# Expert gate rows of a fused attention, mixture-of-experts, recurrence and feed-forward kernel: broadcast through DRAM in place of a TensorE product and a ScalarE copy

**Profiler page.** One profiled execution on the slowest core, in us unless ns is written; L12 is line 12 of the kernel. 1 busy time (PEld: TensorE's weight loads), 2 busy tenths in 40 slices (PEclk: granted clock), 3 DMA queues, 4 the chain that ended last, 5 costly groups with the idle time before them and its releaser, 6 DMA issues.

```text
span 830.2 us, 11482 instructions
## 1 busy us (share of the span) xinstructions
PE 771.1 (93%) x3556; PEld 587.7 (71%) x3556; DVE 626.0 (75%) x1220; ACT 501.2 (60%) x799; POOL 492.2 (59%) x503
## 2 busy tenths in 40 slices
PE   4999799797869999999999999999999999999996
PEld 3778676676547777767777778767877777776775
DVE  4687767699569967896789679877987797777553
ACT  3778445543854575468546754775477457767763
POOL 0059678578947766887685347534754464366343
PEclk9999697889989999999999999999999999999999
DMA  4044342610320120011002100300030000000000
GB/s 139 15 123 144 96 121 74 187 58 1 89 65 26 35 56 1 1 49 54 1 1 78 51 0 1 77 26 0 0 76 26 0 0 13 1 1 8 6 13 13
DMA packets 37903, 35.79 MB, mean 43 GB/s; under 512 B 1633, under 2 KB 30817, under 8 KB 37857
## 3 DMA queue, kind: packets, MB, share of 16 engines
q1 hardware_dynamic: 37856, 35.22, 15.0%
HBM read 21.85 MB, written 13.37 MB: 42 GB/s over the span
## 4 chain that ended last, share of the span: by engine, by line
PE 64%; DVE 15%; POOL 9%; issue 6%; ACT 5%; DMA 1%; DVEq 0%; ACTq 0%; SPq 0%; POOLq 0%
PE bank L444 64%; POOL fbl L1318 3%; POOL acc L1326 3%; DVE fbl L1765 1%; DVE sexp L1575 1%; DVE spread L1567 1%; DVE fbh L1767 1%; POOL tmp L1260 1%; DVE m L1622 1%; POOL tpm L1263 1%; DVE yg L1585 1%; DVE apm L1443 1%; DVE x L1558 1%; DVE pk L1411 1%; DMA conv<-in_conv 1%
## 5 line engine op out<-in xcount | busy, mean ns | idle before, releaser
L1318 POOL TENSOR_TENSOR fbl<-hf,fbh 128x512 fp32r<-128x512 f32 x64 | 82.7, 1292 | 72.7 <-DVE fbh L1767 72.7
L1103 ACT ACTIVATE hf<-bank 128x512 f32<-128x512 f32 x64 | 38.3, 599 | 119.0 <-PE bank L444 111.5
L1260 POOL TENSOR_TENSOR tmp<-apm,tpm 128x31 f32<-128x31 f32 (+15 forms) x124 | 76.3, 615 | 55.4 <-DVE apm L1443 40.6
L1326 POOL TENSOR_TENSOR acc<-acc,yg 128x512 f32<-128x512 f32 x48 | 72.7, 1514 | 20.7 <-DVE yg L1585 20.7
L1263 POOL TENSOR_TENSOR tpm<-tpm,tmp 128x31 f32<-128x31 f32 (+15 forms) x124 | 76.7, 619 | 9.7
L1357 POOL TENSOR_TENSOR fbl<-hf,fbh 128x512 fp32r<-128x512 f32 x28 | 37.0, 1325 | 72.5 <-DVE fbh L1820 72.5
L1765 DVE TENSOR_TENSOR fbl<-hf,fbh 128x512 fp32r<-128x512 f32 x64 | 59.1, 923 | 18.8 <-ACT fbh L1109 18.7
L1767 DVE CAST fbh<-hf 128x512 fp32r<-128x512 f32 x64 | 63.3, 990 | 6.9 <-ACT hf L1114 6.8
L444 PE MATMUL bank<-fal,wfh 128*128 128x512 f32 x160 | 67.6, 423 | 0.0
L444 PE MATMUL bank<-fbl,wmh 128*128 128x512 f32 x128 | 58.6, 458 | 6.6 <-POOL fbl L1318 2.9
L444 PE MATMUL bank<-fah,wfh 128*128 128x512 f32 x160 | 62.5, 391 | 0.0
(11 more groups left out here) (244 smaller groups left out, 2243.1 us busy)
## 6 DMA issues: line engine op xcount, KB each, us to landing
pk<-pack SPq DMA_DIRECT2D x7, 1280.0 KB, 7.2
pack<-pk SPq DMA_DIRECT2D x5, 1280.0 KB, 7.3
ws<-in_wf SPq DMA_DIRECT2D x11, 256.0 KB, 3.0
pack<-pk SPq DMA_DIRECT2D x4, 640.0 KB, 4.6
xs<-in_xh SPq DMA_DIRECT2D x8, 262.0 KB, 2.7
xt<-in_xh SPq DMA_DIRECT2D x8, 262.0 KB, 2.9
ws<-in_wm SPq DMA_DIRECT2D x8, 256.0 KB, 3.5
tt<-ttp SPq DMA_DIRECT2D x4, 512.0 KB, 4.9
```

What stands on the lines that cost most here:

```text
L1103: A.activation(hf[:, 0, :], bank[4][:, :], ACT.Gelu).then_inc(S["gelu_done"], 1)
L1260: G.tensor_tensor(m, a, r, ALU.mult).then_inc(S["t_mul"], 1)
L1318: G.tensor_tensor(fbl[:, sl, :], hf[:, 1, :], f32(fbh[:, sh, :]), ALU.subtract)\
L1326: G.tensor_tensor(acc[:, :], (x1 if e == 1 else acc)[:, :], yg[:, (e - 1) % 2, :], ALU.add)\
```

**Timings so far.**

| | before |
|---|---|
| time, median of 3 (lowest, highest) | 829.32 us (829.28, 830.38) |
| profiled execution: time, span | 832.25 us, 830.2 us |
| granted TensorE clock, mean | 0.969 |
| PE busy | 771.1 us (93%), 3556 matmuls |
| VectorE busy | 626.0 us (75%) |
| ScalarE busy | 501.2 us (60%) |
| GpSimd busy | 492.2 us (59%) |
| share of the chain that ended last | PE 64%, VectorE 15%, GpSimd 9%, issue 6%, ScalarE 5%, DMA 1% |
| DMA | 35.79 MB, mean 43 GB/s |

**Reference program.**

```
logits = x @ router_w.T                    # 8 experts
top2, idx = top_k(logits, 2)
g = softmax(top2)                          # two weights per token
gate[token, e] = g where idx == e, else 0
y = sum over e of gate[:, e] * (gelu(x @ w1[e].T) @ w2[e].T)
```

**Change tried.** The gate rows of a tile (8 x 512, float32) are written to a DRAM tensor `gt`, and for each expert a DMA reads its row 128 times (a source step of 0 over the partitions) into `gb`. The queue of SyncE issues both, in `dense`. The one-hot columns, the matmul into bank 7, the ScalarE copy, the low part of `gtT` and the waits on them go. `gated` waits for the load, on one semaphore for each buffer. One weight piece for tile 0 is loaded after the gate loads of experts 0 and 1, and another after that of expert 4.

```diff
--- before.py
+++ after.py
@@ -80,7 +80,6 @@
         causal = cst[:, C_CAUSAL:C_CAUSAL + 32]
         eye = cst[:, C_EYE:C_EYE + 32]
         centre_w = sb("centre_w", [128, 128])
-        sel = sb("sel", [128, E], F32R)
         s3row = sb("s3row", [128, 128]); wsum = sb("wsum", [128, 24])
         wsm = sb("wsm", [128, 5, 128])
         wr = sb("wr", [128, E])
@@ -90,7 +89,7 @@
         gate = sb("gate", [128, B, E]); iota = sb("iota", [128, E])
         hst = sb("hst", [128, B])
         spv = sb("spv", [128, 12])
-        gtT = sb("gtT", [128, W], F32R)
+        gtT = sb("gtT", [128, W])
         at_x = top[0]
         x1 = sb("x1", [128, W]); x1h = sb("x1h", [128, W], F32R); x1l = sb("x1l", [128, W], F32R)
         x2 = sb("x2", [128, W])
@@ -196,8 +195,8 @@
             inv_in tinit t_diag t_mul t_step t_turned s_zero x_zero sp_step
             texp_ready turn_done turn_ready in_done x_f x_ready os_done s_ready o_copied
             mixl_done mix_act mix_o o_ready osq_done oss_done ors_done og_done wo_done x1_hi
-            r_done lg_ready tk1 tk2 tk3 tk4 tk5 th_done tk6 tk7 gate_ready gtp_done gt_hi gt_ready
-            gbp_done gb_ready up_done gelu_done hi1 lo0 lo1 dn_done yg_ready acc_ready
+            r_done lg_ready tk1 tk2 tk3 tk4 tk5 th_done tk6 tk7 gate_ready gtp_done gt_ready gt_stored
+            gb_in0 gb_in1 up_done gelu_done hi1 lo0 lo1 dn_done yg_ready acc_ready
             lru_proj lru_t lru_a lru_m lru_l lru_mult lru_gx lru_b lru_scan hst_ready x3_hi x3_ready
             g_done u_done g_act glu_f glu_hi fa_ready h1_done h1_act h1_hi fb_ready h2_done h2_act h2_hi f2_ready f2_last
             w3_done out_stored""".split()
@@ -209,7 +208,7 @@
 
 
         START = """turn_done turn_ready x_ready os_done s_ready o_copied x1 d2
-            dn_done lo0 lo1 gelu_done yg_ready acc_ready gb_ready w3_done gt_ready rs3 d3 lg_ready mix_act
+            dn_done lo0 lo1 gelu_done yg_ready acc_ready w3_done gt_ready rs3 d3 lg_ready mix_act
             hst_ready out_stored fa_ready h1_done h2_done fb_ready x4 o_ready rs4 d4 x3_ready
             g_act glu_f""".split()
 
@@ -220,6 +219,8 @@
         def after(name, n):
 
             return S[name], n + CREDIT.get(name, 0)
+
+        gate_rows_out = nc.dram_tensor("gt", (NT * E, W), F32, kind="Internal").ap()
 
         block = ctx.enter_context(nc.Block())
         V, A, P, G = nc.vector, nc.scalar, nc.tensor, nc.gpsimd
@@ -403,15 +404,31 @@
                     load_piece(p)
                 store_pack(s)
                 store_tt(1)
-                load_piece(PIECES[s + 1][1])
 
             def ramp3(m, a, s):
                 load_next(a + 1)
                 store_pack(s)
 
+            def load_gate(m, e, f):
+
+                if e == 0:
+                    sp.wait_ge(*after("gt_ready", m + 1))
+                    sp.dma_start(gate_rows_out[bass.ds(m * E, E), :], gtT[0:E, :]).then_inc(S["gt_stored"], 16)
+                    sp.wait_ge(S["gt_stored"], 16 * m + 16)
+                    if f is not None:
+                        sp.wait_ge(*after("glu_f", FC * f + FC))
+                    else:
+                        sp.wait_ge(S["gram_done"], 2 * (LEAD + 2 + m))
+                if e > 1:
+                    sp.wait_ge(*after("yg_ready", E * m + e - 1))
+                sp.dma_start(gb[:, e % 2, :], gate_rows_out[bass.ds(m * E + e, 1), :].broadcast_to([128, W]))                    .then_inc(S[f"gb_in{e % 2}"], 16)
+
             def dense(m, a, f, inv=0):
-                if isinstance(m, int) and m == 0:
-                    load_piece(PIECES[NT - 1][2])
+                if m is not None:
+                    for e in range(E):
+                        load_gate(m, e, f)
+                        if isinstance(m, int) and m == 0 and e in (1, 4):
+                            load_piece(PIECES[NT - 1][1 if e == 1 else 2])
                 if inv == 1:
                     store_tt(2)
                 if inv == 5:
@@ -460,8 +477,6 @@
                     need(pe, "bt_ready", t)
                 elif t != LEAD + 1:
                     need(pe, "gram_read", 2 * t)
-                    if t == NT - 1:
-                        pe.wait_ge(*after("gb_ready", E))
                 mm(by_seq(bank[beta_bank(t)][:, :]), wsm[:, 0, :], xs[:, :, HALO:HALO + TOK]).then_inc(S["beta_proj"], 1)
 
             def project(t, m):
@@ -579,11 +594,6 @@
                     o = O_UP + e * HID + c * 128
                     mm3(bank[4 + c][:, :], wmh[:, o:o + 128], wml[:, o:o + 128], x1h[:, :], x1l[:, :])\
                         .then_inc(S["up_done"], 1)
-
-            def gate_rows(t, e):
-                pe.wait_ge(*after("gt_ready", t + 1))
-                pe.wait_ge(*after("gb_ready", E * t + e))
-                mm(bank[7][:, :], sel[:, e:e + 1].broadcast_to([128, 128]), gtT[:, :]).then_inc(S["gbp_done"], 1)
 
             def down(t, e):
                 pe.wait_ge(*after("lo0", E * t + e + 1))
@@ -721,7 +731,6 @@
                             up(m, e)
                         if isinstance(m, int) and m in (0, 1) and e == 0:
                             pe.wait_ge(S["gram_read"], 2 * (LEAD + 2 + m))
-                        gate_rows(m, e)
                     if e == 0 and f is not None:
                         output_product(f)
                     if a is not None:
@@ -784,7 +793,6 @@
                     pe.wait_ge(*after("gelu_done", 3 * E * last))
                     glu(f, 0)
                 if f is not None:
-                    pe.wait_ge(*after("gb_ready", E * last))
                     glu(f, 1)
                 if a is not None:
                     head_sums(a)
@@ -1112,9 +1120,6 @@
                         if e == 0 and f is not None:
                             act.wait_ge(S["f2_ready"], FC * f + 4)
                         A.activation(hf[:, 1, :], bank[5][:, :], ACT.Gelu).then_inc(S["gelu_done"], 1)
-                        act.wait_ge(S["gbp_done"], k + 1)
-                        act.wait_ge(*after("yg_ready", E * m + max(e - 1, 0)))
-                        A.activation(gb[:, e % 2, :], bank[7][:, :], ACT.Copy).then_inc(S["gb_ready"], 1)
                     if a is not None and e % 2 == 0 and e:
                         delta_g(a, e // 2)
                     if a is not None and e == 5:
@@ -1515,9 +1520,7 @@
             dve.wait_ge(S["w_in"], 32)
             stt(col(0), ap, -1.0, ap, ALU.mult, ALU.max).then_inc(S["sp_step"], 1)
             dve.wait_ge(S["cst_in"], 16)
-            V.tensor_copy(sel[:, :], cst[:, C_SEL:C_SEL + E])
             tt(centre_w[:, :], ident, mean_w, ALU.subtract).then_inc(S["cen_ready"], 1)
-            V.memset(f32(gtT[:, :]), 0.0)
             V.memset(sexp[:, :, :, :], 0.0)
             V.tensor_copy(pk[:, :, SI, :], rep(eye.rearrange("p (o c) -> p o c", o=1), 1, CT))
             V.memset(hst[:, :], 0.0).then_inc(S["s_zero"], 1)
@@ -1580,7 +1583,7 @@
             def gated(m, e):
                 k = E * m + e
                 dve.wait_ge(*after("dn_done", k + 1))
-                dve.wait_ge(*after("gb_ready", k + 1))
+                dve.wait_ge(S[f"gb_in{e % 2}"], 16 * (E // 2 * m + e // 2 + 1))
                 dve.wait_ge(*after("acc_ready", (E - 1) * m + max(e - 1, 0)))
                 tt(yg[:, e % 2, :], bank[6][:, :], gb[:, e % 2, :], ALU.mult).then_inc(S["yg_ready"], 1)
 
@@ -1681,9 +1684,7 @@
             def gate_rows(a):
 
                 dve.wait_ge(S["gtp_done"], a + 1)
-                V.tensor_copy(gtT[0:E, :], bank[3][0:E, :]).then_inc(S["gt_hi"], 1)
-                dve.wait_ge(S["gt_hi"], a + 1)
-                tt(gtT[32:32 + E, :], bank[3][0:E, :], f32(gtT[0:E, :]), ALU.subtract).then_inc(S["gt_ready"], 1)
+                V.tensor_copy(gtT[0:E, :], bank[3][0:E, :]).then_inc(S["gt_ready"], 1)
 
             def ramp1(a, s):
                 delta_x(a, 0)
```

**Forecast.** The prediction took TensorE to bound the expert stage in the middle tiles. It summed -9.2 (tiles 2 to 6), -2 (tile 1 and second VectorE pass) and +1.5 (waiting) to -9.7 us, giving 819.5 us, range 812 to 828.

**Outcome.** About level: a run takes 0.39% less time than it did.

| | before | after |
|---|---|---|
| time, median of 20 runs each, side by side (lowest, highest) | 831.41 us (826.63, 834.32) | 827.82 us (823.16, 832.20) |
| ratio after / before, 95% interval | | 0.9961 [0.9945, 0.9977] |
| PE busy in the trace, matmuls | 771.1 us, 3556 | 761.3 us, 3492 |
| VectorE, ScalarE busy | 626.0, 501.2 us | 615.6, 468.9 us |
| DMA | 35.79 MB | 52.69 MB |

The changed kernel is about 0.4% faster, 3.6 us between the medians, where 9.7 us were forecast. The work left TensorE and ScalarE as planned; the time mostly did not follow.

What follows compares the result with a forecast made beforehand.

Steps and rivals of the forecast that it cites:

- TensorE bounds the stage, so each product saved there is 0.23 us saved: Expert stage, middle tiles: TensorE is the limit, matmuls start 0.23 us apart, so each removed gate matmul saves about 0.23 us.
- nothing forecast for its gate products: Last tile: GpSimd sets the pace at 3.3 us for an expert, TensorE waits, so its eight gate products gain nothing.
- about 2 us for this pass in all tiles and for tile 1 together: Tile 1 and the second VectorE pass ahead of each tile's first gate matmul: about 2 us gained.
- hidden, as forecast: Middle tiles: store and load land in 5 to 6 us, first product 11.5 us after `gt_ready`; later loads have over 9 us.
- The 1.5 us put on tiles 0 and 1: Tiles 0 and 1: the store queues behind pack stores of 1280 KB taking 7.3 us; 1 to 2 us of waiting.
- The slow case: Gate row loads: reading one DRAM row 128 times takes say 10 us, every expert waits, about 860 us; slower given 0.09.
- The main term: Tiles 2 to 6: eight gate matmuls of 0.23 us removed in each of five tiles, 9.2 us saved.

**Why the prediction was wrong in size.**

**What decided the time.** In the middle tiles (2 to 6) seven of the eight gate products of a tile stood in a stretch in which VectorE was nearly full as well: in 37 us of tile 6 it was busy for 34.74 us (94%) and the record of TensorE's matmuls for 36.51, and the two hand work to each other at every expert. There the removal of a TensorE product turned into a wait of TensorE for VectorE's transposes and additions of the recurrence: of the 9.2 us of 40 products, 7.7 us came back as such waits. The stretch from VectorE's first recurrence step behind the copy into `gtT` to the last product with a gate row took 35.36 us in tile 6 before and 35.31 after. Only the first gate product of each tile gave its time back, since it stood where VectorE was idle and waited for TensorE (2.44 us in tile 6): with the wait for the second VectorE pass over `gtT`, 0.30 to 0.58 us a tile. These five tiles became 2.2 us shorter together, 2.1 of it at that first product.

Further runs bear this out. In tiles 4 to 6, with one of VectorE's subtractions cut to 64 columns, the seven later gate products are worth 0.80 us a tile, and 0.05 us with the subtraction whole. With 40 other TensorE products left out of the kernel before and the gate products kept, the time did not move (829.97 against 829.98 us, ratio 1.0004 [0.9978, 1.0031]). With 40 gate products added it rose by a ratio of 1.0030 [1.0007, 1.0054], about 2.5 us, and not by 9.2 us.

VectorE is not the only limit, though. With the subtraction cut and the gate products gone VectorE had some 6 us less to do in the stretch of tile 6, which became 0.92 us shorter; with the gate products kept, 0.17 us. TensorE, and the hand-overs between the engines, end close behind it.

**The step that failed: "TensorE bounds the stage, so each product saved there is 0.23 us saved".** The 0.23 us is the right distance between two matmuls of a busy TensorE. What was wrong is to multiply it by all 40: the five that come first in their tiles gave theirs back, the 35 others 0.1 us together and not 8. The evidence was a chain that ran over TensorE almost unbroken and a busy record near 100%. A chain follows one path back and does not show a second one that ends just behind it; after the change the chain of the same stretch of tile 6 has TensorE at 43% and not 83.5%. The busy record of a pipelined engine overlaps itself: records last 0.39 us and start 0.23 us apart, so a short wait does not show. The Trainium skill, page Perfetto Trace Analysis, section Identifying the Most-Contended Engine, says that matmul busy time does not measure how near TensorE is to its limit, and to look at MFU (the share of the peak arithmetic rate) and the share of LDWEIGHTS instead. This trace agrees: weight loads took 28.94 of 37 us (78%) before, under VectorE's 94%, and a second gate product for each expert cost only 0.63 us in a tile instead of 1.84.

**The last tile: nothing forecast for its gate products, 1.6 us gained.** The forecast named GpSimd as the limit for its experts, and that held: the products with the gate row come 3.3 to 3.4 us apart before and after (the last one 2.5 us). The gain lies ahead of them. From the first copy into `gtT` to the first product it took 8.20 us before and 6.70 after, since TensorE stood 0.96 us waiting for the second VectorE pass and then made the gate product. The forecast did allow about 2 us for this pass in all tiles and for tile 1 together; tile 1 gave nothing (46.92 and 46.91 us), and the stretch at the head of tiles 2 to 7, where this pass and the tile's first gate product stood, gave 3.6 us in all.

**The loads: hidden, as forecast, and free.** They land in 3.2 us (3.0 to 4.0), store and first load together in about 5 us, and the first product comes 11.9 us after the copy. With the store and all loads left out the kernel took 828.15 us, the same as with them (827.82). The 1.5 us put on tiles 0 and 1 for a store behind large ones were not there in tile 1: it took 46.91 us with the loads and 46.93 us without them. In tile 0 the store did take long, 4.7 us (165.36 to 170.06 us); what that cost cannot be read off, since the clock differs there between the traces. The slow case, a load of one row being far slower than a plain one, did not occur.

**The sum.** Forecast -9.2 for tiles 2 to 6, -2 for the second pass and tile 1, +1.5 for waiting: -9.7 us. Measured in the traces -2.2 for tiles 2 to 6, -1.6 for the last tile, 0 for tile 1 and 0 for the loads: -3.8 us, beside -3.6 us between the medians. The direction and the hiding of the loads were right. The main term was four times too large even if the whole gain of tiles 2 to 6 is put down to it; 3.6 of the 3.8 us lie at the head of each tile, at the second pass and the first gate product, and only 0.1 us at the 35 other gate products of tiles 2 to 6.

**What is open.** No run shows how far VectorE would have to be relieved to get all 9.2 us: with the shorter subtraction tiles 4 to 6 fell by 1.15 us each for the eight products, not 1.84, and what holds the rest is not known; in tile 2 the products were worth no more with VectorE relieved (0.46 us) than without (0.53). The medians alone do not show that the two reliefs help each other: the gate products are worth 7.0 us by them with VectorE relieved (827.0 against 820.0 us) and 3.6 us without (831.4 against 827.8 us), but the ratios to the kernel before were 0.9860 [0.9808, 0.9913], from four executions, and 0.9953 [0.9932, 0.9974], and the intervals of the two differences overlap. The traces are firmer: in tiles 4 to 6, which ran at full clock in all four kernels, the gate products are worth 0.38 us a tile with VectorE full and 1.15 us with it relieved, the same in each of the three tiles to 0.04 us.

**What to carry to other kernels.**

Before pricing a saving on the engine that the chain names, take the busy time of all engines in a window of that stage alone: where a second one is at 90% or more and the two exchange work at every step, expect a small part of the saving (here 2.2 of 9.2 us) until the second is relieved too. Then price each instruction by where it stands: a product on which the second engine waits idle gives its time back, one beside a full second engine does not. Test a limit by adding work as well as by taking it away; in tiles 4 to 6 extra products cost about a third of their length, which shows the slack directly. A row spread over the partitions by a load whose source step is 0 landed as fast here as a plain load of its size (3.2 us for 256 KB beside 3.0 to 3.5), so with the store ahead of it (about 5 us together) it stays hidden where the next use lies further off than that.

**What the runs showed of the hardware.**

Part of VectorE's busy time in these tiles looks like waiting inside its instructions. The cast into `fbh` takes 0.42 us where GpSimd is idle and up to 1.52 us beside a GpSimd operation. VectorE, then GpSimd, in tile 6 of the changed kernel:

```profile
658.73 0.42 DVE L1768 CAST fbh<-hf 128x512 fp32r<-128x512 f32 x1
661.79 1.52 DVE L1768 CAST fbh<-hf 128x512 fp32r<-128x512 f32 x1
...
671.70 1.51 DVE L1768 CAST fbh<-hf 128x512 fp32r<-128x512 f32 x1
```

```profile
661.35 1.67 POOL L1331 TENSOR_TENSOR acc<-x,yg 128x512 f32<-128x512 f32 x1 [0.82 <-DVE yg L1588]
...
671.19 1.74 POOL L1292 TENSOR_TENSOR texp<-tb,cst 128x512 f32<-128x512 f32 x1
```

The cast of 661.79 ends at 663.31, 0.29 us after GpSimd's addition ended (663.02); that of 671.70 ends at 673.21, 0.28 us after GpSimd's product (672.93). Five of the seven casts in this stretch take 1.27 to 1.52 us. The Trainium skill, page SBUF — State Buffer, section SBUF: two separate sides, says that the two engines share a pair of ports, and that a GpSimd operation or a VectorE operation of certain kinds (in a two-port mode, or with two inputs in SBUF) takes it as a lock for the whole instruction, so the later one waits for the earlier. The trace agrees, with 0.85 to 1.1 us for each such cast, some 5 us in the 29 us of a tile's experts. No run here took GpSimd's work away to see what that would give.

The same kernel's executions lie up to 9 us apart (823.16 to 832.20 us), and TensorE's clock differs between them (mean granted clock 0.975 in the fastest, 0.962 in the slowest). In the profiled execution of the changed kernel it went to the 1.2 GHz level for about 10 us late in tile 0, after TensorE had stood 2.03 us for VectorE's transposes:

```profile
203.82 1.91 PE L461 MATMUL bank<-gs,spread 128*128 128x64 f32 x8 [2.03 <-DVE spread L1570]
...
206.06 0.63 PE L461 MATMUL bank<-fbh,wml 128*128 128x512 f32 x1
```

Before, the same step had waited 1.58 us and the products after it ran at the 2.4 GHz level, their records 0.39 us long in place of 0.63. That the longer wait brought the fall about is not shown. That execution had also lost 1.8 us before the changed code begins (the first copy into `gtT` came at 160.18 us, before at 158.41). These 1.8 and 2.5 us against the 3.8 us gained are why its span is about that of before (830.4 and 830.2 us) although the kernel is faster by its median.
